# The third merge's normalisation and sums moved to GpSimd, a four-bank projection, and a shorter last gather batch in a two-layer graph and expert network

### What is the reference?

```python
x = x + L0_gnn(layernorm(x))          # attention phases 0 and 1
x = x + L0_ffn(layernorm(x))
x = x + L1_gnn(layernorm(x))          # attention phase 2
x = x + L1_ffn(layernorm(x))

def L1_gnn(h, src, dst):              # N = 3125, H = 8, DH = 32
    q, k, v = split(h @ W_qkv + b_qkv)
    score = einsum('ehd,ehd->eh', q[dst], k[src]) * DH ** -0.5
    ex = exp(score - segment_max(score, dst)[dst])
    attn = ex / segment_sum(ex, dst)[dst]
    h_new = segment_sum(attn[:, :, None] * v[src], dst)
    h_out = transpose(h_new, (0, 2, 1)).reshape(n, 256)   # features in (d h) order
    return (h_out + h) @ W_out + b_out
```

### What was edited?

The tuple that places the accumulator additions in the third edge phase changes. The last batch of every edge phase gathers four tiles of rows and not ten. In the third merge GpSimd writes the normalised x, in head order, into z, which ScalarE did before in (d h) order; VectorE's `scaled` writes its two products and their sum in head order into one of two pairs of tiles, and GpSimd adds that sum to z; the rows of Wout are loaded in head order by eight DMAs; the projection uses four PSUM banks, two of them those of the window loop; ScalarE's window loop becomes a hardware loop in this merge as in the others.

```diff
--- before.py
+++ after.py
@@ -36,6 +36,7 @@
 NB = 48
 NGRP = NB * GG
 NS = NGRP * S
+LAST = (NT2 + NW - 1) * S - (NB - 1) * G
 PC = 2
 PQ = NGRP // PC
 HEAD = W
@@ -581,7 +582,7 @@
             NZ = 2 if dots else 5
 
 
-            DONE = (2, 3, 3, 4, 4) if dots else (0, 1, 2, 3, 4)
+            DONE = (0, 1, 1, 4, 5) if dots else (0, 1, 2, 3, 4)
             TURNS = (GG, None) if dots else (2, 4)
             name = f"e{l}_"
             with phase() as ph:
@@ -652,16 +653,17 @@
 
                 @block.gpsimd
                 def _(pool):
-                    def gather(n, k, r):
+                    def gather(n, k, r, count=G):
                         pool.wait_ge(s_ld[k], r * 32 + 32)
-                        for q in range(G):
+                        for q in range(count):
                             pool.wait_ge(s_z, n * G + (q + 1))
                             pool.sem_inc(s_go, 1)
                             g.indirect_dma_start(
                                 out=rowbuf[k][:, q, 0:ATT[l]["ROW"]], out_offset=None, in_=row_tab[l],
                                 in_offset=bass.IndirectOffsetOnAxis(ap=idx[k][:, q:q + 1], axis=0)
                             ).then_inc(s_rows[k], 16)
-                    over(pool, 0, NB, K, gather)
+                    over(pool, 0, NB - 1, K, gather)
+                    gather(NB - 1, (NB - 1) % K, (NB - 1) // K, LAST)
 
                 @block.scalar
                 def _(act):
@@ -868,14 +870,14 @@
                                         p_q[q][:].rearrange("p (r d) -> p r d", r=2),
                                         ALU.mult).then_inc(s_mul, 1)
 
-                    def batch(n, k, r, wins=None, ahead=True):
+                    def batch(n, k, r, wins=None, ahead=True, count=G):
 
                         def add_before(lo, hi):
                             if wins is not None:
                                 for q in range(lo, hi):
                                     add_up(n - 1, (k - 1) % K, q, wins, ahead)
 
-                        dve.wait_ge(s_rows[k], r * (16 * G) + 16 * G)
+                        dve.wait_ge(s_rows[k], r * (16 * G) + 16 * count)
                         if dots:
                             multiply(n, k, 0)
                             for q in range(NG):
@@ -939,7 +941,8 @@
                         for k in range(K):
                             batch(i * K + (k + 1), *slot(0, i, k + 1, K), wins[k * GG:(k + 1) * GG])
                     for n in range(turns * K + 1, NB):
-                        batch(n, n % K, n // K, windows_of(mybir.EngineType.DVE, n - 1), ahead=n - 1 + K < NB)
+                        batch(n, n % K, n // K, windows_of(mybir.EngineType.DVE, n - 1), ahead=n - 1 + K < NB,
+                              count=G if n < NB - 1 else LAST)
                     wins = windows_of(mybir.EngineType.DVE, NB - 1)
                     for g in range(GG):
                         add_up(NB - 1, (NB - 1) % K, g, wins, False)
@@ -992,7 +995,9 @@
                     to = [sb(f"{name}to{k}", [128, KC, 128], F32, ph) for k in range(2)]
                     rtwo, stwo, vtwo = [sb(name + n, [W, NW], F32, ph) for n in ("rtwo", "stwo", "vtwo")]
                     p_to = ph.enter_context(nc.psum_tensor(name + "p_to", [128, 512], F32))
-                    p_o = [ph.enter_context(nc.psum_tensor(f"{name}p_o{k}", [128, 512], F32)) for k in range(2)]
+                    p_o = [ph.enter_context(nc.psum_tensor(f"{name}p_o{k}", [128, 512], F32)) for k in range(2)] + p_w
+                    more = [sb(f"{name}more{k}", [W, 5, D], F32, ph) for k in range(2)]
+                    s_part = sem(name + "part")
                     s_old, s_ln, s_bias, s_row, s_to, s_fo, s_po, s_eo, s_two = [
                         sem(name + n) for n in ("old", "ln", "bias", "row", "to", "fo", "po", "eo", "two")]
 
@@ -1011,10 +1016,10 @@
                             if j + 1 < hi:
                                 outward_turn(pe, j + 1)
                             pe.wait_ge(s_fo, j + 1)
-                            if j >= 2:
-                                pe.wait_ge(s_eo, j - 1)
+                            if j >= 4:
+                                pe.wait_ge(s_eo, j - 3)
                             for c in range(KC):
-                                last = mm(p_o[j % 2][0:W, 0:D], to[j % 2][:, c, 0:W], wo[:, c, :],
+                                last = mm(p_o[j % 4][0:W, 0:D], to[j % 2][:, c, 0:W], wo[:, c, :],
                                           start=c == 0, stop=c == KC - 1)
                             last.then_inc(s_po, 1)
 
@@ -1031,7 +1036,7 @@
 
                         for j in range(lo, hi):
                             dve.wait_ge(s_po, j + 1)
-                            v.tensor_tensor(xcur[:, j, :], xcur[:, j, :], p_o[j % 2][0:W, 0:D], ALU.add
+                            v.tensor_tensor(xcur[:, j, :], xcur[:, j, :], p_o[j % 4][0:W, 0:D], ALU.add
                                             ).then_inc(s_eo, 1)
                             if j > lo:
                                 dve.wait_ge(s_eo, j)
@@ -1109,8 +1114,11 @@
                                      allow_slow_non_contiguous=True).then_inc(s_gld, 16)
                         sp.dma_start(gb[:], t[f"gate_b{f}"].to_broadcast([W, NE])).then_inc(s_gld, 16)
                         if l == 2:
-                            sp.dma_start(wo[:], t["Wout"].rearrange("(c p) o -> p c o", p=128)).then_inc(s_old, 16)
                             sp.dma_start(bo[:], t["bout"].to_broadcast([W, D])).then_inc(s_old, 16)
+                            by_head = t["Wout"].rearrange("(d h) o -> h d o", h=H)
+                            for h in range(H):
+                                at = h * (D // H)
+                                sp.dma_start(wo[at % 128:at % 128 + D // H, at // 128, :], by_head[h]).then_inc(s_old, 16)
                         xn_rows = xn_tab[f].rearrange("(w p) d -> p w d", p=W)
                         for w0, w1 in GROUPS:
                             sp.wait_ge(s_norm if l == 1 else s_st, w1)
@@ -1123,11 +1131,19 @@
                     g.iota(winof[:], pattern=[[W, NV]], base=0, channel_multiplier=0,
                            allow_small_or_imprecise_dtypes=True).then_inc(s_iota, 1)
                     if l == 2:
-                        pool.wait_ge(s_old, 32)
+                        for j in range(NW):
+                            g.tensor_scalar(z[:, j, :].rearrange("p (h d) -> p d h", h=H),
+                                            xcur[:, j, :].rearrange("p (d h) -> p d h", h=H),
+                                            mean[:, j:j + 1], rstd[:, j:j + 1], ALU.subtract, ALU.mult).then_inc(s_ln, 1)
+                        pool.wait_ge(s_old, 16 * (1 + H))
                         for c in range(0, NW, 5):
                             pool.wait_ge(s_ln, c + 5)
                             g.tensor_tensor(xcur[:, c:c + 5, :], xcur[:, c:c + 5, :],
                                             bo[:].unsqueeze(1).to_broadcast([W, 5, D]), ALU.add).then_inc(s_bias, 5)
+                        for c in range(0, NW, 5):
+                            pool.wait_ge(s_part, c + 5)
+                            g.tensor_tensor(z[:, c:c + 5, :], z[:, c:c + 5, :], (part, more)[c // 5 % 2][0][:], ALU.add
+                                            ).then_inc(s_row, 5)
 
                 @block.tensor
                 def _(pe):
@@ -1163,7 +1179,8 @@
                         for lo, hi in GROUPS:
                             gates(pe, lo, hi)
                     else:
-                        pe.wait_ge(s_old, 32)
+                        pe.wait_ge(s_old, 16 * (1 + H))
+                        pe.wait_ge(s_ev, NV + 2)
                         outward(pe, 0, 15)
                         pe.wait_ge(s_gld, 32)
                         gates(pe, 0, 5)
@@ -1179,29 +1196,13 @@
                     if l == 0:
                         load(act)
                     act.sem_inc(s_ev, 2)
-
-                    def attention_input(lo, hi):
-
-                        for j in range(lo, hi):
-                            a.activation(z[:, j, :], xcur[:, j, :], ACT.Identity, scale=rstd[:, j:j + 1],
-                                         bias=shift[:, j:j + 1]).then_inc(s_ln, 1)
-
-                    if l == 2:
-                        attention_input(0, 12)
                     act.wait_ge(s_hx, 1)
                     a.activation(hr[:], hx[:], ACT.Exp, scale=scale).then_inc(s_hr, 1)
-                    if l == 2:
-                        for j in range(NV):
-                            act.wait_ge(s_p, j + 3)
-                            a.activation(acc2[:, j, :], p_w[j % 2][:, 0:RW], ACT.Copy).then_inc(s_ev, 1)
-                            if 12 + j < NW:
-                                attention_input(12 + j, 13 + j)
-                    else:
-                        with act.Fori(0, NV // 2) as i:
-                            for k in range(2):
```

(19 more changed lines are left out.)

### What did one profiled run look like?

The page is one execution under the profiler, slowest core; times in us unless marked ns, Lnnn a source line. Parts: engine busy times, 40 slices in busy tenths (PEclk is TensorE's granted clock), DMA queues, the critical chain, the costliest instruction groups (busy, mean ns, idle before and its releaser), DMA issues. The chain is left out here.

```text
span 3406.5 us, 55058 instructions
## 1 busy us (share of the span) xinstructions
PE 2623.3 (77%) x12376; PEld 2114.4 (62%) x12377; DVE 2016.8 (59%) x4614; ACT 1291.2 (38%) x2957; POOL 1687.9 (50%) x1714
## 2 busy tenths in 40 slices
PE   4688887865888878766995748888887656699993
PEld 3466665654666666555995436666666545699993
DVE  4577676755677767565224748888888773411112
ACT  3233343323333333231331245566556424133331
POOL 0677777713777777401552047777777410122220
PEclk9677777787667777766997878888888776699997
DMA  5566666614665666315777267777877301555555
GB/s 97 151 155 157 158 160 159 152 38 121 154 161 152 156 157 158 87 33 198 214 212 178 67 192 227 225 231 224 235 217 230 108 0 39 214 183 177 182 186 149
DMA packets 211590, 535.97 MB, mean 157 GB/s; under 512 B 61860, under 2 KB 102159, under 8 KB 203337
## 3 DMA queue, kind: packets, MB, share of 16 engines
q0 software_dynamic: 96192, 284.94, 32.3%
q1 hardware_dynamic: 112649, 248.51, 23.7%
q10 hardware_dynamic: 2688, 1.82, 0.2%
HBM read 495.45 MB, written 39.68 MB: 157 GB/s over the span
## 5 line engine op out<-in xcount | busy, mean ns | idle before, releaser
L660 POOL DMA_INDIRECT e_rowbuf<-row_tab,e_idx x1440 | 1430.6, 993 | 787.9 <-DMA e_gates<-gate_tab 333.0
L130 PE MATMUL e_p_z<-e_rowbuf,e_hot 125*126 125x264 f32 (+2 forms) x2880 | 923.2, 477 | 21.4 <-DVE e_rowbuf L926 16.1
L130 PEld LDWEIGHTS e_p_z<-e_rowbuf,e_hot 125*126 125x126 f32 x2880 | 643.6, 234 | 173.8 <-issue 38.5
L130 PE MATMUL e_p_q<-z,e_codet 125*125 x960 | 319.2, 496 | 78.1 <-issue 58.5
L732 ACT ACTIVATE e_zb<-e_p_z 30x264 f32<-30x264 f32 (+1 forms) x480 | 174.8, 378 | 521.8 <-PE e_p_z L130 518.9
L1743 ACT ACTIVATE x_ht<-x_p_h,x_pack 128x128 f32<-128x128 f32 x704 | 200.7, 368 | 437.5 <-PE x_p_h L130 437.5
L130 PEld LDWEIGHTS x_p_h<-x_xt,x_pack 128*128 128x128 f32 x2816 | 337.0, 194 | 6.0
L130 PE MATMUL x_p_h<-x_xt,x_pack 128*128 128x128 f32 x2816 | 337.4, 277 | 0.0
L130 PE MATMUL x_p_y<-x_w,x_ht 128*128 x1408 | 323.4, 379 | 0.0
L130 PEld LDWEIGHTS e_p_q<-z,e_codet 125*125 125x125 f32 x960 | 229.4, 249 | 139.4 <-issue 91.4
L1664 POOL DMA_INDIRECT y_tab<-x_yb,x_home x120 | 119.2, 993 | 394.4 <-DVE x_yb L1771 391.1
(11 more groups left out here) (328 smaller groups left out, 3045.4 us busy)
## 6 DMA issues: line engine op xcount, KB each, us to landing
e_codet<-code_tab SPq DMA_DIRECT2D x144, 610.4 KB
x_pack<-in_pack SPq DMA_DIRECT2D x56, 1030.0 KB, 5.1
x_pack<-in_pack SPq DMA_DIRECT2D x64, 516.0 KB, 3.7
e_rowbuf<-row_tab,e_idx POOLq DMA_INDIRECT x1440, 5.5
x_got<-y_tab SPq DMA_DIRECT2D x20, 560.0 KB
x_w<-in_w SPq DMA_DIRECT2D x16, 512.0 KB, 9.3
x_w<-in_w SPq DMA_DIRECT2D x8, 1024.0 KB, 12.7
row_tab<-kv SPq DMA_DIRECT2D x5, 1120.0 KB
```

The lines of the kernel that those rows point to most:

```text
L130: return nc.tensor.matmul(*args, **kw)
L660: g.indirect_dma_start(out=rowbuf[k][:, q, 0:ATT[l]["ROW"]], out_offset=None, in_=row_tab[l], in_offset=bass.IndirectOffsetOnAxis(ap=idx[k ...
```

### How fast was the old version?

| what | value |
|---|---|
| median time | 3404.3 us |
| profiled execution, its own time | 3408.47 us |
| its span | 3406.5 us |
| TensorE matmul busy | 2623.3 us (77%) |
| VectorE busy | 2016.8 us (59%) |
| GpSimd busy | 1687.9 us (50%) |
| ScalarE busy | 1291.2 us (38%) |
| mean granted TensorE clock | 0.791 |
| the 1440 row gathers (L660), GpSimd busy, mean | 1430.6 us, 993 ns |
| third merge, first DMA issue to start of the softmax sums | 2710.43 to 2760.71 us |

### What did the forecast say?

VectorE was taken as tightest in the third edge phase, TensorE and GpSimd close, and gathers as setting the first two. Gains 14 + 6 + 12 - 4 = 28 us gave 3376 us, range 3352 to 3396.

### What happened to the run time?

Faster: a run takes 1.3% less time than it did.

The changed kernel takes 3360.84 us (median of 4 executions, 3354.97 to 3369.67) where the kernel before takes 3405.62 us beside it (3398.11 to 3409.64). The ratio is 0.9873, 95% interval 0.9845 to 0.9902, so some 43 us are gained. The profiled execution took 3358.72 us, its span 3357.0 us. TensorE is busy for 2592.0 us, VectorE for 2012.4 us, ScalarE for 1274.9 us, GpSimd for 1710.2 us; the mean granted TensorE clock is 0.804.

A forecast was written before the change was run, and what follows sets the result against it.

The forecast's parts named there:

- The places of the additions: Third edge phase: two 0.43 us additions leave the score loop and fill VectorE's wait for the maxima; 14 us gain over 48 batches.
- The discount from 0.6 to 0.3 us a batch: Third edge phase: VectorE alone would give 0.6 us per batch; 0.3 counted because TensorE and GpSimd cap it.
- The short last batch: First two edge phases: six gathers fewer save only VectorE's exposed wait for rows; 3 us each, 6 us together.
- no gain was to be had in the third phase: Third edge phase: no wait for rows like that of the first two phases, so fewer gathers gain nothing.
- The third merge: Third merge: five groups at 3.6 us could give 18 us, 12 counted; 4 us taken off for the window loop.
- the product's price in head order: Third merge: VectorE's products written in head order fall from 2.47 us to 1.46 us each.
- the handed sum: Third merge: one 1.49 us VectorE sum per five windows goes to GpSimd at about 3.0 us.
- four banks were to let TensorE run ahead: Third merge, after the first group: four banks let TensorE run ahead until its own 2.1 us per window bind.
- The 4 us of loss in the window loop: Third merge's window loop: GpSimd's normalisation runs beside VectorE's one-hots, which had stalled beside a GpSimd addition; 4 us loss.
- the slow case: Window loop: 25 GpSimd normalisations of some 2 us lock VectorE out, costing 30 us; ends at 3416 us; slower, chance 0.06.

### Why was the prediction right, and where its sizes were off?

The main cause of the measured gain of 43 us is threefold, and each part was measured by undoing it alone: the new places of the accumulator additions in the third edge phase (19 us by the ratio: 3380.48 us without them), the head order in which the third merge writes its products (16 us: 3376.97 us with the old order and all else of the change), and the six gathers that the last batch of each phase leaves out (11 us: 3374.74 us with ten). The forecast was a faster kernel at 3376 us, range 3352 to 3396; the median was 3360.84 us. The direction and the range held. The forecast gain of 28 us was 15 us too small: 5 us of that lie in the short last batch, 8 us in the third merge, and 2 to 5 us in the places, so all the terms were sized too low.

1. The places of the additions: 14 us forecast, 16 us by the trace. The reason given was that two additions in the score loop held back the handover of the scores, and that VectorE's wait for the running maxima had room for them. The rows show it: with the old places VectorE waited 62.0 us for the maxima over the phase, with the new ones 21.7 us. The prediction did not count the wait for the exponentials, which fell as well, from 16.1 to 0.3 us. The discount from 0.6 to 0.3 us a batch was of the right size and had the wrong reason. It was said that TensorE and GpSimd's gathers would cap the gain, and a batch was put at 13.8 us, the time of ten gathers; but it took 14.48 us in the kernel before, so the gathers had room, and they still waited 48.5 us for TensorE's sums in the changed kernel, 56.7 us in the one before. What took a part of the gain back was VectorE itself: the moved additions wait for the reduction before them and for one another, 37.7 us where it was 8.9 us. The granted clock rose in the phase from 0.85 to 0.87; whether that is an effect of the closer work or adds to it stays open.

2. The short last batch: 3 us in each of the first two phases were forecast, 11 us for both were measured. The term that was sized too low took VectorE's mean wait for rows, 3.7 us, as all that the last batch could give. As a wait it was nearly right: VectorE's last waits for rows were 3.33 and 4.80 us. But with ten gathers the last batch cost more than its wait: from the last weighting of rows but one to the last it took 12.60 and 14.54 us in the two phases, with four gathers 7.86 and 7.60 us, 11.7 us less together. Over all eight profiled runs the difference is smaller: the mean is 13.1 and 13.9 us in the two with ten gathers, 9.2 and 9.1 us in the six with four, 8.7 us less together. What lies behind the last weighting adds 3.5 us in the mean: from there to the load of the group heads it took 10.3 or 10.4 us in both phases of the six, and 10.4 to 12.8 us in the two. Most of what the wait leaves over shows at TensorE. It stood idle for about 4 us behind the late scores of the second phase and went on at the lower of its two clocks for a time: the eight matmuls behind the gap took 3.34 us with ten gathers put back, 3.65 us in the kernel before and 1.92 us with four gathers, and the last twenty 6.21, 6.82 and 4.60 us. Over the last distance of the second phase the granted clock was 0.61 before and 1.00 after. In the first phase of the kernel before the clock was back for the last twenty matmuls, 4.69 us as in the changed kernel. That no gain was to be had in the third phase, where VectorE hardly waits for rows, was right: its last two weightings lie 13.56 us apart with four gathers and with ten.

3. The third merge: 12 us of gain less 4 us of loss were forecast, 16 us of gain were measured. The 12 us came from 3.6 us for each group of five windows, 2.0 us of them from two shorter products and 1.5 us from one sum handed to GpSimd, with a discount. Of the terms, the product's price in head order was right (1.46 us forecast, 1.48 us measured, from 2.47 us). What stood beside it was not: the handed sum was to give the rest, and four banks were to let TensorE run ahead. With two banks the merge took the same 168.1 us, and with the sum back on VectorE also 168.1 us. The head order alone carried 13 us of the merge (181.0 us with the old order), 10.3 us of them from the first product on, where the ten products are shorter by 9.9 us in sum: VectorE's time in the products came back whole, its time in the sums not at all. It writes the 32 values of a head next to each other, where the old order wrote them eight elements, 32 bytes, apart. The Trainium skill, page "SBUF — State Buffer", section "Door 1: The DMA port swizzle", says that SBUF has lines of 16 bytes and that an access which crosses to a new line pays. The trace agrees in direction, 2.47 us against 1.48 us for 1280 elements of a partition; no run here tells the width of the line.

4. The 4 us of loss in the window loop, where GpSimd's normalisation was to stop VectorE's one-hots, did not come. From the load of the group heads to the first softmax instruction it took 50.3 us before and 46.7 us after, with other runs of the same code at 46.6 to 49.8 us. GpSimd's 25 normalisations, 1.50 us each and not far from the 2 us feared for the slow case, let the one-hots through: a pair took 0.6 to 0.8 us beside them. It is the five bias additions, 2.89 us each, that block: four one-hots took 8.92 us beside them. Before, those additions were spread over the loop, each stopping it for about 3 us (3.74 us for four one-hots); now they come at its end, when few windows are left. The Trainium skill, page "SBUF — State Buffer", section "Who interferes with whom", says that VectorE and GpSimd share a pair of ports, and that of two instructions that need it the first holds it to its end. The additions agree with it; that a queue of 25 GpSimd instructions hardly slowed VectorE's one-hots is not what its rule alone would lead one to expect.

What stays open: the gain of GpSimd's normalisation by itself was not measured. The merge with the very same code took 168.1, 167.9 and 171.7 us in three runs, and the old one 184.9 and 181.8 us, so 3 us of it cannot be given to any part. The ratios are coarse too: that of the changed kernel is known to 10 us either way, so the 11 us of the short batch rest on the traces more than on the ratio. The two kernels that differ from the changed one only in what proved worth nothing, two banks (3361.48 us) and VectorE's own sum (3363.42 us), lie beside it at 0.9875 and 0.9879.

### What carries over to other kernels?

Look at the order in which an engine writes before moving its work to another one: a change of layout on both sides of a product, paid by how a weight is loaded, gave what the handed-off sum and twice the banks did not. Work that must be done somewhere is best put where its engine already waits for another, but count the waits that it brings with it. Where an engine is starved at the end of a phase, price the clock too: the matmuls behind the gap can run at the lower clock, and that time comes on top of the gap's. In the second phase here the last batch took 14.54 us with ten gathers and 7.60 us with four, and only 4.80 us of the difference was a wait for rows.

### What did the runs show of the hardware?

- VectorE's products of two SBUF operands, 125 x 1280 in float32, took 1.48 us with contiguous runs of 32 elements in the output and 2.47 us with the output stepping eight elements.
- The second product of the second group took 4.17 us beside GpSimd's sum of 4.00 us, where its like takes 1.49 us; both engines were stretched in that one place:

```profile
2740.55 4.17 DVE L1388 TENSOR_TENSOR m_more<-m_acc,m_sm 125x1280 f32<-125x1280 f32 x1
```

```profile
2739.38 4.00 POOL L1145 TENSOR_TENSOR z<-z,m_part 125x1280 f32<-125x1280 f32 x1 [10.69 <-DVE m_part L1393]
```

- GpSimd's normalisation of 256 elements took 1.50 us with the output in head order and 1.29 us in natural order, while its sum of 1280 elements from two operands took 2.89 us. These are two different operations, but of the two the one on a fifth of the elements took about half the time.
- Two additions in a row on VectorE, the second waiting on the first's semaphore, start some 0.64 us apart where one takes 0.43 us.
- Twenty matmuls on 258 columns took 4.59 or 4.60 us in six runs in which TensorE's granted clock was 0.96 to 1.00 over the end of the phase, 6.21 us in one where it was 0.83 and 6.82 us in one where it was 0.76.
